# A graph attention layer on one core: attention terms kept on chip, edge lists worked on in columns, last block cut short

**Trace summary.** How to read it: one execution, slowest core, us unless ns; L and a number is a source line. 1 busy time by engine, 2 the same in 40 slices (tenths; PEclk the granted TensorE clock), 3 DMA queues, 4 the chain that set the end, 5 groups by cost and what they waited for, 6 DMA issues and landing times.

```text
span 1417.3 us, 40010 instructions
## 1 busy us (share of the span) xinstructions
PE 1046.8 (74%) x15400; PEld 801.2 (57%) x15420; DVE 1097.6 (77%) x2483; ACT 498.1 (35%) x900; POOL 884.3 (62%) x762
## 2 busy tenths in 40 slices
PE   4879989922677777677776368878888888777577
PEld 2434444412566566565665357767776777666455
DVE  7987778634778778778877597988898889778772
ACT  3212222202666666656665221222122122221121
POOL 1860000007878778777777777777777777777750
PEclk9989999966989898998998668999999989988788
DMA  6569897228999999999999999999999999999910
GB/s 232 84 53 80 86 81 89 53 23 337 324 364 322 354 344 308 369 329 312 367 334 322 384 313 370 380 375 369 377 365 381 378 363 401 356 363 350 372 38 33
DMA packets 144619, 394.55 MB, mean 278 GB/s; under 512 B 36605, under 2 KB 51453, under 8 KB 144560
## 3 DMA queue, kind: packets, MB, share of 16 engines
q0 software_dynamic: 103920, 332.68, 63.8%
q1 hardware_dynamic: 40640, 61.07, 21.0%
HBM read 417.59 MB, written 24.80 MB: 312 GB/s over the span
## 4 chain that ended last, share of the span: by engine, by line
DVE 39%; DMA 26%; PE 18%; issue 11%; POOL 3%; ACT 1%; DVEq 1%; SPq 0%; POOLq 0%; ACTq 0%
DMA rows<-zrows,idxr 18%; PE acc L1441 8%; DVE work L819 6%; PE acc L1415 6%; DMA yo<-in_x 5%; DVE work L784 3%; DVE er_e L788 3%; POOL rows L543 3%; DVE rs L596 2%; DVE stats L580 2%; PE tb L1345 2%; PE acc L1345 2%; DMA er_d<-er_t 1%; DVE work L631 1%; DVE rs L597 1%
## 5 line engine op out<-in xcount | busy, mean ns | idle before, releaser
L543 POOL DMA_INDIRECT rows<-zrows,idxr x720 | 826.3, 1148 | 449.3 <-issue 379.4
L1441 PE MATMUL acc<-rows,work 128*32 128x257 bf16 (+1 forms) x11520 | 391.6, 301 | 198.7 <-DVE work L819 195.6
L1441 PEld LDWEIGHTS acc<-rows,work 128*32 128x32 bf16 x11520 | 337.2, 107 | 254.0 <-DVE work L819 168.6
L1415 PE MATMUL acc<-work 128*128 128x256 f32 x576 | 168.5, 459 | 93.2 <-DVE work L769 80.5
L1195 ACT ACTIVATE prob_e<-logit 128x36 f32<-128x36 f32 x80 | 18.6, 233 | 618.6 <-DVE logit L803 618.6
L819 DVE TENSOR_TENSOR work<-work,prob_b 128x768 bf16<-128x768 bf16 x240 | 216.6, 957 | 4.3
L1345 PE MATMUL acc<-rows,hT_hi 128*128 128x512 bf16 x620 | 192.2, 390 | 21.2 <-DVE er_t L631 17.8
L1415 PEld LDWEIGHTS acc<-work 128*128 128x128 f32 x576 | 132.0, 234 | 125.5 <-DVE work L769 92.2
L1205 ACT ACTIVATE osum<-acc,rden 32x256 f32<-32x256 f32 x320 | 149.2, 466 | 21.7 <-DVE rden L830 11.6
L784 DVE TENSOR_TENSOR work<-work,er_b 128x1152 f32<-128x1152 bf16 x81 | 110.0, 1358 | 28.3 <-DMA er_b<-er_d 22.4
L1245 ACT ACTIVATE work<-iota_w,w_code 128x256 f32<-128x256 f16 x288 | 118.6, 495 | 24.3 <-PE acc L1415 23.9
(11 more groups left out here) (162 smaller groups left out, 1230.2 us busy)
## 6 DMA issues: line engine op xcount, KB each, us to landing
xt<-in_x SPq DMA_DIRECT2D x29, 512.0 KB
rows<-zrows,idxr POOLq DMA_INDIRECT x720
zrows<-osum SPq DMA_DIRECT2D x19, 516.0 KB
out<-yo SPq DMA_DIRECT2D x11, 512.0 KB
er_b<-er_d SPq DMA_DIRECT2D x21, 256.0 KB, 6.1
yo<-in_x SPq DMA_DIRECT2D x9, 512.0 KB
rows<-in_L_gnn_W SPq DMA_DIRECT2D x8, 512.0 KB, 8.5
x_d<-xt SPq DMA_DIRECT2D x8, 512.0 KB
```

Of the source, the lines that this page charges most:

```text
L543: pool.indirect_dma_start(rows[:, sl, c, :], None, zrows[:, :], bass.IndirectOffsetOnAxis(ap=idxr[:, sl, c:c + 1], axis=0), bounds_check=l ...
L1415: ins = mm(acc[0][:, HIGH * s:HIGH * (s + 1)], lows[:, c, :], codes[:, c, :], start=(c == 0), stop=(c == C - 1))
L1441: ins = mm(at[SUB * h:SUB * (h + 1), 0:n], spread[sl][:, c, 2 * h + t, :], z[:, z0:z0 + n], start=(c == 0 and t == 0 and lo == 0), stop=(c ...
```

**Timings so far.**

| what | value |
|---|---|
| time, median of 3 (lowest to highest) | 1415.51 us (1414.51 to 1418.1) |
| the profiled execution's own time | 1419.14 us |
| its span in the trace | 1417.3 us |
| TensorE busy | 1046.8 us, 74% |
| VectorE busy | 1097.6 us, 77% |
| ScalarE busy | 498.1 us, 35% |
| GpSimd busy | 884.3 us, 62% |
| DMA | 394.55 MB, mean 278 GB/s |
| packets | 144619, of them 36605 under 512 B |
| `er_b` loads from `er_d` | 21 of 256.0 KB |
| VectorE, one third of a window's spread (L819) | 957 ns, 240 times |
| ScalarE, one code mark (L1245) and the Relu over nine (L1248) | 495 ns and 2216 ns |

**Reference program.**

```python
h = jnp.maximum(_layernorm(x, axis=-1), 0.0)
z = jnp.einsum('ni,hif->nhf', h, W)
el = jnp.einsum('nhf,hf->nh', z, a_l)
er = jnp.einsum('nhf,hf->nh', z, a_r)
e = jax.nn.leaky_relu(el[src] + er[dst], 0.2)
m = jax.ops.segment_max(e, dst, num_segments=N)
ex = jnp.exp(e - m[dst])
s = jax.ops.segment_sum(ex, dst, num_segments=N)
alpha = ex / s[dst]
x = x + jax.ops.segment_sum(alpha[:, :, None] * z[src], dst, num_segments=N).reshape(N, 1024)
h = jnp.maximum(_layernorm(x, axis=-1), 0.0)
W1 = jnp.zeros((1024, 1024)).at[dst, src].add(edge_weight)
x = x + h @ W1.T + bias
```

**Patch.**

- `er` is no longer stored to DRAM. It is kept in `er_all`; once per block VectorE multiplies it into a diagonal, TensorE spreads the diagonal over all partitions by a product with ones, and ScalarE copies the result to `er_b`.
- The loaded edge lists are turned as they are; places, indices out of range and codes are worked out in columns on VectorE, where GpSimd had done it in rows. Locating the windows moves behind the second and third pair of tiles.
- W's split into halves goes ahead of tile 1's work, and the edge lists are loaded last.
- The z row's end (`z_row`) comes before the er products (`z_right`); the gathers of windows 0 and 1 stand ahead of the flag.
- Window 79, which has no node, is left out, and of window 78, with 4 nodes, only the last 2 chunks are gathered and used; the flag also asks that these hold its edges.

```diff
+ENDQ = -(-N // SUB) - 1
+ENDC = 2
...
-            sp.dma_start(edges_i[:, 1:COLS + 1], dst.rearrange("(p j) -> p j", p=P)).then_inc(edges_loaded, 16)
-            sp.dma_start(edges_i[1:P, 0:1], dst.rearrange("(p j) -> p j", p=P)[0:P - 1, COLS - 1:COLS],
-                         allow_slow_non_contiguous=True).then_inc(edges_loaded, 16)
-
             def load_x(t, slot, n=P):
                 sp.dma_start(xz[slot][0:n, :], x[bass.ds(t * P, n), :]).then_inc(x_loaded[slot], 16)
 
-            for t in range(2):
-                load_x(t, t)
             for k in range(KD):
+                if k % 2 == 0 and k < 4:
+                    load_x(k // 2, k // 2)
                 sp.dma_start(w_in[:, k, :].rearrange("p (h f) -> p h f", h=HEADS),
                              W[:, k * P:(k + 1) * P, :].rearrange("h p f -> p h f")).then_inc(w_loaded[k], 16)
             sp.dma_start(al_b, a_l.rearrange("h f -> (h f)").partition_broadcast(P)).then_inc(vecs_loaded, 16)
             sp.dma_start(ar_b, a_r.rearrange("h f -> (h f)").partition_broadcast(P)).then_inc(vecs_loaded, 16)
             sp.dma_start(bias_b[:, :], bias.partition_broadcast(P)).then_inc(vecs_loaded, 16)
+            sp.dma_start(edges_i[:, 1:COLS + 1], dst.rearrange("(p j) -> p j", p=P)).then_inc(edges_loaded, 16)
+            sp.dma_start(edges_i[1:P, 0:1], dst.rearrange("(p j) -> p j", p=P)[0:P - 1, COLS - 1:COLS],
+                         allow_slow_non_contiguous=True).then_inc(edges_loaded, 16)
...
-                sp.dma_start(er_d[:, bass.ds(t * P, P)].rearrange("h p -> p h"),
-                             er_t[:, slot * HEADS:(slot + 1) * HEADS],
-                             allow_slow_non_contiguous=True).then_inc(z_stored[slot], 16)
...
-            sp.dma_start(er_d[:, TILES * P:SUBPAD * SUB].rearrange("h p -> p h"), ones[:, 0:HEADS],
-                         allow_slow_non_contiguous=True).then_inc(er_tail_stored, 16)
-            sp.wait_ge(er_tail_stored, 16)
-
-
-            sp.wait_ge(z_stored[0], 32 * (TILES // 2))
-            sp.wait_ge(z_stored[1], 32 * (TILES // 2))
-
-            def load_er(b):
-                sp.dma_start(er_b[:, :, :, :].rearrange("p h s d -> p h (s d)"),
-                             er_d[:, bass.ds(b * P, P)].partition_broadcast(P)).then_inc(er_loaded, 16)
+            sp.wait_ge(z_stored[0], 16 * (TILES // 2))
+            sp.wait_ge(z_stored[1], 16 * (TILES // 2))
...
-            step.link(nc.gpsimd.tensor_copy(place_f, dst_i))
-            step.link(nc.gpsimd.tensor_copy(index_f, src_i))
-            step.link(nc.gpsimd.tensor_scalar(place_f, place_f, cnt[0:NSUB, 3:4], None, ALU.subtract))
-            step.link(nc.gpsimd.tensor_scalar(far, place_f, 0.0, far_col[0:NSUB, :], ALU.is_lt, ALU.mult))
-            step.link(nc.gpsimd.tensor_scalar(far2, place_f, float(SUB - 1), far_col[0:NSUB, :], ALU.is_gt, ALU.mult))
-            step.link(nc.gpsimd.tensor_tensor(far, far, far2, ALU.add))
-            step.link(nc.gpsimd.tensor_tensor(far, far, index_f, ALU.add))
-            place_w = place_f[0:NWSUB]
-            step.link(nc.gpsimd.tensor_scalar(code_f, index_f[0:NWSUB], 1.0 / P, -127.0 / 256.0, ALU.mult, ALU.add))
-            step.link(nc.gpsimd.tensor_scalar(code_f, code_f, ROUND, None, ALU.add))
-            step.link(nc.gpsimd.tensor_scalar(code_f, code_f, ROUND, None, ALU.subtract))
-            step.link(nc.gpsimd.tensor_scalar(low_f, code_f, -float(P), None, ALU.mult))
-            step.link(nc.gpsimd.tensor_tensor(low_f, low_f, index_f[0:NWSUB], ALU.add))
-            step.link(nc.gpsimd.tensor_scalar(code_f, code_f, float(SUB), None, ALU.mult))
-            step.link(nc.gpsimd.tensor_tensor(code_f, code_f, place_w, ALU.add))
-            step.link(nc.gpsimd.tensor_scalar(mark, place_w, 0.0, float(FARSRC), ALU.is_lt, ALU.mult))
-            step.link(nc.gpsimd.tensor_tensor(code_f, code_f, mark, ALU.add))
-            step.link(nc.gpsimd.tensor_scalar(mark, place_w, float(SUB - 1), float(FARSRC), ALU.is_gt, ALU.mult))
-            nc.gpsimd.tensor_tensor(code_f, code_f, mark, ALU.add).then_inc(windows_placed, 1)
+            step.link(nc.gpsimd.tensor_copy(dst_f, dst_i))
+            nc.gpsimd.tensor_copy(src_f, src_i).then_inc(windows_placed, 1)
...
+            for s in range(2):
+                gather(s, s, False)
             fit = fits(pool)
             with pool.If(fit):
-                for s in range(2):
-                    gather(s, s, False)
                 for s in range(2, SPB):
                     gather(s, s, True)
-                with pool.Fori(1, TILES) as b:
+                with pool.Fori(1, TILES - 1) as b:
                     for s in range(SPB):
                         gather(SPB * b + s, s, True)
+                for q in range(SPB * (TILES - 1), ENDQ):
+                    gather(q, q % SPB, True)
+                gather(ENDQ, ENDQ % SPB, True, C - ENDC)
...
+            def z_dots(slot, vec, to, done, count):
+
+                for h in range(HEADS):
+                    ins = nc.vector.tensor_tensor_reduce(
+                        out=junk[:, 0:F], in0=acc[slot][:, h * F:(h + 1) * F], in1=vec[:, h * F:(h + 1) * F],
+                        scale=1.0, scalar=0.0, op0=ALU.mult, op1=ALU.add, accum_out=to[:, h:h + 1])
+                    if h == HEADS - 1:
+                        ins.then_inc(done, 1)
+                        v.wait_ge(done, count)
+                    else:
+                        step.link(ins)
...
+            def z_row(t, slot, use):
...
+                z_dots(slot, al_b, zt[slot][:, ZW:ROW], z_row_ready, t + 1)
                 step.link(nc.vector.tensor_copy(el_all[:, bass.ds(t * HEADS, HEADS)], zt[slot][:, ZW:ROW]))
+
+            def z_right(t, slot):
+
+                er = er_t[:, slot * HEADS:(slot + 1) * HEADS]
+                z_dots(slot, ar_b, er, z_acc_free, t + 1)
+                step.link(nc.vector.tensor_copy(er_all[:, bass.ds(t * HEADS, HEADS)], er))
+
+            def z_post(t, slot, use):
+                z_row(t, slot, use)
+                z_right(t, slot)
...
+            w_rest(2, 4)
+            z_norm(1, 1, 1)
+            w_rest(4, KD)
+            z_lo(1, 1)
+            z_norm(2, 0, 2)
...
+            z_pair(1, (find_picks, find_starts))
+            z_pair(2, (check_starts, lambda: None))
...
+            v.wait_ge(windows_taken, 1)
+            at = dloc[:, 0:NSUB * C].rearrange("p (q c) -> p q c", c=C)
+            step.link(nc.vector.tensor_tensor(at, at, thr[:, :].unsqueeze(2).to_broadcast([P, NSUB, C]), ALU.subtract))
+            step.link(nc.vector.tensor_scalar(far, dloc[:, 0:NSUB * C], 0.0, float(FARSRC), ALU.is_lt, ALU.mult))
+            step.link(nc.vector.tensor_scalar(far2, dloc[:, 0:NSUB * C], float(SUB - 1), float(FARSRC),
+                                              ALU.is_gt, ALU.mult))
+            step.link(nc.vector.tensor_tensor(far, far, far2, ALU.add))
+
+            z_post(TILES - 2, 0, TILES // 2)
+
             v.wait_ge(windows_taken, 2)
+            step.link(nc.vector.tensor_tensor(idx[:, 2 * C:NSUB * C], idx[:, 2 * C:NSUB * C], far[:, 2 * C:], ALU.add))
             for q in range(2):
                 nc.vector.tensor_copy(idxr[:, q, :], idx[:, q * C:(q + 1) * C]).then_inc(idx_ready, 1)
 
-            z_post(TILES - 2, 0, TILES // 2)
+            z_row(TILES - 1, 1, TILES // 2)
...
+            def diag_er(b):
+
+                if not isinstance(b, int) or b > 0:
+                    v.wait_ge(er_spread, b)
+                nc.vector.tensor_tensor(er_diag, ident[:, None, :].to_broadcast([P, HEADS, P]),
+                                        er_all[:, bass.ds(b * HEADS, HEADS)].unsqueeze(2).to_broadcast([P, HEADS, P]),
+                                        ALU.mult).then_inc(er_diag_ready, 1)
...
+                    if s == 1:
+                        diag_er(b + 1)
...
+                end = ENDQ % SPB if last else SPB - 1
+                for s in range(end + 1):
+                    attend_window(b, s, end=last and s == end)
...
+                diag_er(0)
                 prepare(0, 0, 1)
-                v.wait_ge(windows_taken, 4)
+                v.wait_ge(windows_taken, 3)
+                place = dloc[:, 0:NWSUB * C]
+                step.link(nc.vector.tensor_scalar(w_code[:, :], w_low[:, :], 1.0 / P, -127.0 / 256.0, ALU.mult, ALU.add))
+                step.link(nc.vector.tensor_scalar(w_code[:, :], w_code[:, :], ROUND, None, ALU.add))
+                step.link(nc.vector.tensor_scalar(w_code[:, :], w_code[:, :], ROUND, None, ALU.subtract))
+                step.link(nc.vector.scalar_tensor_tensor(w_low[:, :], w_code[:, :], -float(LOW), w_low[:, :],
+                                                         ALU.mult, ALU.add))
+                step.link(nc.vector.scalar_tensor_tensor(w_code[:, :], w_code[:, :], float(SUB), place,
+                                                         ALU.mult, ALU.add))
```

(205 more changed lines are left out.)

153 lines of the change are left out of this document (65 added, 88 removed).

**Predicted.** The prediction took some 1000 us of the kernel to be gathers with the DMA engines 99% busy in the stretch shown, with gains outside them: 1415.5 - 18 - 20 - 18 = 1359 us, range 1340 to 1379.

**Outcome.** New time over old: 0.9664, so faster.

The changed kernel takes 1374.51 us (median of 4 executions, 1373.01 to 1378.41), the kernel before 1416.8 us beside it: a ratio of 0.9664, 95% interval 0.9625 to 0.9702. The two profiled executions have spans of 1372.4 and 1417.3 us, 44.9 us apart, and it is these 44.9 us that the traces can place. To place them, the timeline of ScalarE gives two kinds of marks: the start of its copy of a tile's z (one per tile, when the tile's product is done) and the start of its exponential (one per window). The lead is how much earlier a mark comes than in the kernel before. All numbers are us.

A forecast was written before the change was run, and what follows sets the result against it.

The forecast's parts named there:

- The step to the first gathers: Between last z and first gathers: the 21.11 us last er_d store replaced by the z row store, about 4; gain 18 us.
- The projection: Projection of z, to about 300 us: 13 us from removed er_d stores, 5 from GpSimd, 2 from W's earlier split; gain 20 us.
- The stores' share: From 80 to 220 us: without er_d stores, most of TensorE's 19.4 idle us should come back, 13 us.
- W's 2 us: Start of the kernel: W's earlier split gives 2 us, since the moved edge work comes back as VectorE time.
- GpSimd's share: From 40 to 80 us, GpSimd busy 37.80 us and VectorE doing few instructions: shorter GpSimd work gives 5 us.
- The gather stage: Gathers: er_b loads go, about 5 of 395 MB; three engines get one instruction more per block; counted as zero.
- The worst case named in the forecast: Building blocks: er_b's copy behind code marks stalls VectorE; 32 times 2 us eats all gains, 1423 us; slower 0.05.
- The end: Last block, from 1352.04 us: the empty last window's gathers and landing go, the window before is already gathered; gain 18 us.

**Why the prediction was right, and where it missed.**

The forecast was 1359 us in a range of 1340 to 1379, faster; measured were 1374.5. The sum was three gains of 18, 20 and 18 us and a gather stage counted as zero. The direction and the places of the gains were right, the forecast time was 15 us too low, and three terms were off. That the measured time fell into the range is in part luck: the projection gave 13.6 us more than forecast, and the gather stage lost 20.9 us where no loss was forecast.

**What makes the kernel faster.** Two removals in the start carry the result; with both, the first window of the gather stage (window 0) is reached 53.0 us earlier. With the stores of er to DRAM put back (and the row store's wait for the er products), the kernel took 1399.3 us, 24.8 more than changed, and window 0 came 29.5 us later. With only GpSimd's arithmetic on the edge lists put back, it took 1397.7 us, 23.2 more, and window 0 came 27.8 us later (in the execution of 1407.24 us, the one with a trace). The two delays add up to 57.3 us, near the 53.0, but not place by place: in the projection they are 16.6 and 27.1 us where 33.6 was won, in the step to window 0 they are 13.7 us where 19.4 was won. The shorter last block adds 12.8 us, and the place of a copy of er_b behind other work loses 26.2 us.

**The step to the first gathers: right.** The forecast took 18 us from replacing the 21.11 us of the last er store by the store of the last rows, 4 us by an estimate for which it names no row; that store took 5.12 us. From the last tile's copy of z to window 0 the gain is 19.4 us. By the two chains, 16.0 us of it are the shorter store, 2.3 us come ahead of the store, which no longer waits for the er products, and 1.0 us lies between the store's end and the first gather (1.93 us before, 0.90 after); more than that the place of the gathers ahead of the flag can't have given. With the er stores back this step became 12.9 us longer. The 21.11 us had company: another 2 KB of single elements, `er_d<-ones`, went out right behind and landed after 21.3 us. It went with the change and wasn't put back.

**The projection: right in kind, too small.** The forecast was 20 us (13 from the stores, 5 from GpSimd, 2 from W's order); it was 33.6. The stores' share was well sized: with them put back, 13.1 us by tile 12 and 16.6 us by tile 19. The forecast read it from ScalarE's copy of z, which waited for the stores, and from the loads of x behind them; by the chain of waits the loads carry it, with 12.3 to 13.3 us each while the stores are there and 3.7 us without. No run shows W's 2 us alone; at tile 2 the lead is 2.9 us. GpSimd's share was mis-sized: 5 us were forecast for it, and the lead over the kernel before grows by 17 us from tile 2 to tile 4, where GpSimd had worked. The forecast saw that VectorE was "busy" 37.56 us for 74 instructions but took only part of it as waiting. In fact the small instructions had been waiting inside their own durations: on 128 x 1 elements they took 1886 ns in the kernel before while GpSimd worked, 219 ns in the changed one, and 1910 ns with the arithmetic put back. By the Trainium skill's page "SBUF — State Buffer", section "Summary: rules for kernel authors", when a VectorE instruction has two inputs in SBUF while a GpSimd instruction reads SBUF, the second to issue "fully blocks" until the first finishes. The trace agrees, with 1910 against 219 ns for instructions with two such inputs, and 424 ns unchanged for instructions with one input in the accumulators. Copies of 128 x 4 elements, which have one input, were slowed as well, one of them to 1.76 us from 0.17.

**The gather stage: the step that failed.** The forecast counted the removed er_b loads against one more instruction per block and said zero. Windows 0 to 31, in which the engines also build W1, lost 28.5 us. The cause was seen and set aside: ScalarE's copy of er_b stands behind nine code marks and a Relu, 5.9 us together in one block's timeline, and often behind the marks' own wait for TensorE, and VectorE waits for it, 62.2 us in the eight blocks. With nothing but the copy moved ahead of the marks, the kernel took 1348.3 us, 26.2 less, and the lead over the kernel before at window 32 was 51.2 us instead of 24.5. The forecast assumed that the DMA queue would take up these stalls. It takes up most but not all: over these blocks VectorE waited 12.5 us for gathers, and 61.7 us with the copy moved, so 49.2 us of the stalls would have been waited anyway, while two other waits for ScalarE were 13.3 us, and 0.4 us with the copy moved. The DMA share from 400 to 600 us is 0.88 where the kernel before has 0.95. The worst case named in the forecast, 64 us, had the stalls about right and what came through too large. Later the lead grows by 7.6 us from window 32 to window 77, but only by 1.5 us if read from window 33, and by 4.5 us with the copy moved. The loads of er_b that are gone (about 11 blocks of 0.256 MB at the 375 GB/s of that stage are 7.5 us by estimate) may be part of it; no run isolates them.

**The end: right in kind, too large.** The forecast was 18 us, as the window before the empty one is already gathered; from window 77's exponential to the end the gain is 12.8 us. Window 78 has only two chunks left to gather, and by then VectorE waits for no gather of it; its scores wait for VectorE itself, which has no idle time there (timeline of the changed kernel):

```profile
1316.91 2.69 DVE L836 TENSOR_TENSOR work<-work,prob_b 128x768 bf16<-128x768 bf16 x3
1319.52 0.45 DVE L786 TENSOR_TENSOR work<-iota_d,dloc 128x288 bf16<-128x288 f32 x1
1320.01 1.36 DVE L790 TENSOR_TENSOR work<-work,er_b 128x1152 f32<-128x1152 bf16 x1
1321.40 1.35 DVE L794 TENSOR_REDUCE er_e<-work 128x36 f32<-128x1152 f32 x1
...
1323.25 0.69 DVE L909 TENSOR_TENSOR yo<-tb,yo 128x512 f32<-128x512 f32 x1
...
1326.26 0.20 DVE L817 TENSOR_TENSOR logit<-er_e,rows 128x36 f32<-128x36 f32 x1
```

Window 77's spread, the preparing of window 78 and the norm of the block before fill the time between the two exponentials, 10.8 us where it was 12.6. The empty window's own 11.6 us are what went. This was read from the two traces; the cut of the last block wasn't undone in a run.

The terms: 33.6 + 19.4 - 28.5 + 7.6 + 12.8 = 44.9 us, against 56 forecast. The projection's gain above the forecast and the gather stage's loss partly cancelled.

**What to carry to other kernels.**

When a value comes from an engine instead of a DMA, look at what stands ahead of it in that engine's queue: a copy of 0.58 us, placed in each of eight blocks behind 5.9 us of other work that often waited itself, cost 26.2 us of the time, and placed ahead of it nothing that the runs show. When an engine shows a long busy time over few instructions, compare the mean of one form with its mean in a stretch where the engine beside it, here GpSimd, is idle: the surplus here, 1910 ns while GpSimd worked against 219 without, was waiting. A stall in a stage bound by transfers isn't free because transfers are queued: here 49.2 of 62.2 us were hidden, and with the waits that followed on them 26.2 us of the time were lost.

**What the runs showed of the hardware.**

A store of 2 KB as 512 single elements, issued behind a store of rows, took 11.92 and 14.56 us in the chain of the kernel with the er stores put back, while the 274.1 KB of the last tile's rows took 5.12 us in the changed kernel. Loads of 512 KB that stood behind such stores took 12.3 to 13.3 us, and 3.7 us without them. GpSimd's arithmetic of 50 us on the edge lists delayed the projection by 27.9 us, although its results weren't used, and in the traces the delay looks like VectorE work.
